# Splitting six block products of the second FFN product instead of four, and transposing fifteen row blocks by DMA

### What is the reference?

```python
# x: (8, 2048, 2048) float32; one sequence per core
def attn(x, Wq, Wk, Wv, Wo):                    # attention over the features
    q, k, v = x @ Wq, x @ Wk, x @ Wv
    s = swapaxes(q, 1, 2) @ k / sqrt(64)         # 2048 x 2048
    o = softmax(s) @ swapaxes(v, 1, 2)
    return swapaxes(o, 1, 2) @ Wo

def absmean_quant(w):                            # to -1, 0, +1
    return sign(w) * (abs(w) >= 0.7 * mean(abs(w)))

def ffn(x, w1, b1, w2, b2):                      # w1: 8192 x 2048, w2: 2048 x 8192
    h = gelu(x @ absmean_quant(w1).T + b1, approximate=False)
    return h @ absmean_quant(w2).T + b2

x = layernorm(x + attn(x))
x = layernorm(x + ffn(x))
```

### What does the change do?

- Two more block products of the second FFN product, P5 and P3, are two-level: all of P1, P7, P2, P4 and P5 in both halves, and P3 in the first half only (the last unit, `u` = 13, stays one-level). So 11 of the 14 units are two-level instead of 8. The weight sums for them are 48 chunks instead of 32: every odd group of the first FFN product does a second chunk. The sums are formed in place in `lin`, and one store writes all four pieces.
- VectorE now adds a P5 result in two places per quadrant, and the norms move: those of the upper rows into unit P3 and the last unit, those of the others to the unit after.
- For the row blocks 0 to 14, `x2` is written by two DMA transposes each, issued by SyncE, instead of by 16 transposes on TensorE and a copy by ScalarE. Block 15 goes as before.
- In the first unit of the second product three of the four evictions come before the sums for the next unit, instead of none.

```diff
@@ -267,8 +266,11 @@
         wb_slot = {"P1": 0, "P6": 5, "P7": 1, "P2": 2, "P4": 6, "P5": 4, "P3": 3}
 
 
-        l_order = ("P1", "P7", "P2", "P4")
-        two_level = lambda u: f_order[u % 7] in l_order
+        l_order = ("P1", "P7", "P2", "P4", "P5", "P3")
+        two_level = lambda u: f_order[u % 7] in l_order and u != 13
+        NC = 8 * len(l_order)
+
+        chunk_of = lambda g: g - 1 + g // 2
         NU = 14
         tf0 = [sum(14 if two_level(q) else 7 for q in range(u)) for u in range(NU)]
         vf0 = [sum(7 if two_level(q) else 4 for q in range(u)) for u in range(NU)]
...
@@ -366,22 +368,20 @@
                     elif c == 1:
                         g.wait_ge(v_xt, 8)
                     else:
-                        g.wait_ge(d_l3[c % 2], 16 * (c // 2))
+                        g.wait_ge(d_lo[c % 2], 16 * (c // 2))
                     g.dma_start(out=bass.AP(lin[c % 2], 0, [[4096, P], [2048, 2], [1, 2048]]),
                                 in_=bass.AP(w2_c, wb_slot[l_order[c // 8]] * P * NG * H + c % 8 * 2 * H,
                                             [[NG * H, P], [16 * H, 2], [1, 2 * H]])).then_inc(d_li[c % 2], 16)
 
                 l_load(0)
                 l_load(1)
-                for c in range(32):
+                for c in range(NC):
                     g.wait_ge(v_l, c + 1)
-                    o = c // 8 * 4 * P * 8192 + c % 8 * 1024
-                    g.dma_start(out=bass.AP(w2_l, o, [[8192, P], [P * 8192, 3], [1, 1024]]),
-                                in_=lout[:]).then_inc(d_lo, 16)
-                    g.dma_start(out=bass.AP(w2_l, o + 3 * P * 8192, [[8192, P], [512, 2], [1, 512]]),
-                                in_=bass.AP(lin[c % 2], 512, [[4096, P], [1024, 2], [1, 512]])
-                                ).then_inc(d_l3[c % 2], 16)
-                    if c + 2 < 32:
+                    g.dma_start(out=bass.AP(w2_l, c // 8 * 4 * P * 8192 + c % 8 * 2048,
+                                            [[16384, P], [P * 16384, 2], [1, 2048]]),
+                                in_=bass.AP(lin[c % 2], 0, [[4096, P], [2048, 2], [1, 2048]])
+                                ).then_inc(d_lo[c % 2], 16)
+                    if c + 2 < NC:
                         l_load(c + 2)
 
                 def resid(r):
...
@@ -449,6 +449,14 @@
                 def xres(s):
                     sy.dma_start(out=xz[s % 3][:], in_=rows(x_tm, s)).then_inc(d_xr[s % 3], 16)
 
+                def x2_turn(s):
+
+                    sy.wait_ge(v_xb, s + 1)
+                    for a in range(2):
+                        sy.dma_start_transpose(
+                            out=bass.AP(x2, a * 16384 + s % 2 * 8192 + s // 2 * P, [[32768, P], [H, 8], [1, P]]),
+                            in_=xb[s % 2][:, a * H:a * H + H]).then_inc(d_xt[s % 2], 16)
+
                 def qload(q):
                     if q < NQ:
                         which, j = qseq[q]
...
@@ -509,11 +519,11 @@
                     else:
                         p = l_order.index(name)
                         if hf == 0:
-                            sy.wait_ge(d_lo, 16 * 8 * (p + 1))
                             for b in range(2):
-                                sy.wait_ge(d_l3[b], 16 * 4 * (p + 1))
-                        f = {"P5": 0, "P6": 1, "P4": 2, "P7": 3}[subs[k]]
-                        piece = bass.AP(w2_l, (4 * p + f) * P * 8192, [[8192, P], [1, 8192]])
+                                sy.wait_ge(d_lo[b], 16 * 4 * (p + 1))
+                        f = {"P5": 0, "P7": 1, "P4": 2, "P6": 3}[subs[k]]
+                        piece = bass.AP(w2_l, (4 * p + f // 2 * 2) * P * 8192 + f % 2 * 512,
+                                        [[16384, P], [1024, 16], [1, 512]])
                     sy.dma_start(out=wb[c % 4][:], in_=piece).then_inc(d_wb[c % 4], 16)
 
                 def hload(l):
...
@@ -730,8 +738,6 @@
                     m.then_inc(t_y, 1)
                     if n == 3:
                         t.wait_ge(a_m, 64)
-                    if jc == 3 and s >= 1:
-                        x2_transposes(s - 1)
 
...
@@ -746,12 +752,14 @@
                 t.wait_ge(v_s, s_cnt(0, "P7"))
 
                 t.wait_ge(v_y, 61)
-                t.wait_ge(a_xc, 8)
+                for b in range(2):
+                    t.wait_ge(d_xt[b], 32 * 4)
                 product(0, "P1", 0)
                 t.wait_ge(v_xt, x_cnt(0, 0))
                 product(0, "P5", 0)
                 t.wait_ge(v_y, 62)
-                t.wait_ge(a_xc, 15)
+                t.wait_ge(d_xt[0], 32 * 8)
+                t.wait_ge(d_xt[1], 32 * 7)
                 product(0, "P1", 1)
                 x2_transposes(NB - 1)
                 t.wait_ge(v_y, 64)
@@ -759,7 +767,7 @@
                 product(0, "P6", 0)
                 t.wait_ge(a_c, 1)
                 product(0, "P2", 0)
-                t.wait_ge(a_xc, 16)
+                t.wait_ge(a_xc, 1)
                 product(0, "P2", 1)
                 t.wait_ge(v_xt, x_cnt(0, 1))
                 product(0, "P5", 1)
@@ -883,7 +891,7 @@
                         one_level(u)
                 u = NU - 1
                 for i in range(4):
-                    t.wait_ge(v_f, vf0[u - 1] + i + 1)
+                    t.wait_ge(v_f, ev(u - 1, ("11", "21", "12", "12")[i]))
                     for kg in range(4):
                         if i == 0:
                             w_ready(w0[u] + kg)
...
@@ -1130,26 +1143,34 @@
                     v.tensor_tensor(out[:], two(h_bank[name]), src[:], op=ALU.add).then_inc(v_u, 1)
 
                 l_in = lambda c, half, q: bass.AP(lin[c % 2], half * 2048 + q * 512, [[4096, P], [1024, 2], [1, 512]])
-                l_out = lambda f: bass.AP(lout, f * 1024, [[3072, P], [512, 2], [1, 512]])
+
+                def l_sum1(c):
+                    v.wait_ge(d_li[c % 2], 16 * (c // 2 + 1))
+                    v.tensor_tensor(l_in(c, 0, 0), l_in(c, 0, 1), l_in(c, 0, 0), op=ALU.subtract, saturate=False)
+
+                def l_sum3(c):
+                    v.tensor_tensor(l_in(c, 0, 1), l_in(c, 1, 1), l_in(c, 0, 1), op=ALU.subtract, saturate=False)
+
+                def l_sum2(c):
+                    v.drain()
+                    v.tensor_tensor(l_in(c, 1, 1), l_in(c, 1, 1), l_in(c, 0, 0), op=ALU.subtract, saturate=False)
+
+                def l_sum4(c):
+                    v.drain()
+                    v.tensor_tensor(l_in(c, 1, 0), l_in(c, 1, 0), l_in(c, 1, 1), op=ALU.subtract, saturate=False
+                                    ).then_inc(v_l, 1)
 
                 def l_sums(c):
-                    v.wait_ge(d_li[c % 2], 16 * (c // 2 + 1))
-                    if c >= 1:
-                        v.wait_ge(d_lo, 16 * c)
-                    v.tensor_tensor(l_out(0), l_in(c, 0, 1), l_in(c, 0, 0), op=ALU.subtract, saturate=False)
-                    v.tensor_tensor(l_in(c, 0, 1), l_in(c, 1, 1), l_in(c, 0, 1), op=ALU.subtract, saturate=False)
-                    v.drain()
-                    v.tensor_tensor(l_out(1), l_in(c, 1, 1), l_out(0), op=ALU.subtract, saturate=False)
-
-                def l_sums_late(c):
-                    v.drain()
-                    v.tensor_tensor(l_out(2), l_in(c, 1, 0), l_out(1), op=ALU.subtract, saturate=False
-                                    ).then_inc(v_l, 1)
+                    l_sum1(c)
+                    l_sum3(c)
+                    l_sum2(c)
+                    l_sum4(c)
 
                 for g in range(NG):
                     nxt = g + 1 < NG
+                    extra = chunk_of(g) + 1 if g % 2 else None
                     if g >= 1:
-                        l_sums(g - 1)
+                        l_sums(chunk_of(g))
                     v.wait_ge(t_h, h_cnt(g, "P6"))
                     v.wait_ge(a_c, g + 1)
                     if g >= 1:
@@ -1159,7 +1180,9 @@
                     add_up(ub, "P6", ua)
                     if g >= 1:
                         hsums(g - 1)
-                        l_sums_late(g - 1)
+                        if extra is not None:
+                            l_sum1(extra)
+                            l_sum3(extra)
                     else:
                         x2_sums(1, 1)
                         x2_sums(3, 0)
@@ -1171,11 +1194,15 @@
                         x2_sums(3, 1)
                     if nxt:
                         w1_add(2 * g + 2)
+                    if extra is not None:
+                        l_sum2(extra)
                     v.wait_ge(t_h, h_cnt(g, "P5"))
                     v.wait_ge(v_u, u_cnt(g, "U3"))
                     add_up(uc, "P5", uc)
                     if nxt:
                         w1_add(2 * g + 3)
+                    if extra is not None:
+                        l_sum4(extra)
                     v.wait_ge(t_h, h_cnt(g, "P4"))
                     if g >= 1:
                         v.wait_ge(a_h, a_cnt(g - 1, "21"))
@@ -1189,8 +1216,7 @@
                         w1_sums_late(g + 1)
 
                 hsums(NG - 1)
```

(89 more changed lines are left out.)

### What does the profiler show before the change?

The page is one execution under the profiler, slowest core; times in us unless marked ns, Lnnn a source line. Parts: engine busy times, 40 slices in busy tenths (PEclk is TensorE's granted clock), DMA queues, the critical chain, the costliest instruction groups (busy, mean ns, idle before and its releaser), DMA issues.

```text
span 2788.3 us, 33873 instructions; the slowest of 8 cores (2779.4 to 2788.3 us)
## 1 busy us (share of the span) xinstructions
PE 2744.0 (98%) x13048; PEld 1258.8 (45%) x13048; DVE 1546.5 (55%) x1760; ACT 846.0 (30%) x762; POOL 364.8 (13%) x290
## 2 busy tenths in 40 slices
PE   8999999999999999999999999999999999999998
PEld 4544444444444444444444444444444444444443
DVE  1321123339997866758777777777733661226614
ACT  0464545640001112234555555555510000200002
POOL 2000000000000001320000000000000480003900
PEclk9999999999999999999999999999999999999999
DMA  9999999978989987984666677666687894657953
GB/s 162 294 332 292 302 267 233 300 218 206 217 244 246 251 239 200 273 248 154 203 203 204 208 215 215 212 200 199 207 274 238 270 315 182 245 208 266 300 196 136
DMA packets 226559, 653.58 MB, mean 234 GB/s; under 512 B 12128, under 2 KB 155744, under 8 KB 174688
## 3 DMA queue, kind: packets, MB, share of 16 engines
q1 hardware_dynamic: 126144, 452.78, 49.5%
q0 software_dynamic: 34592, 118.54, 18.8%
q10 hardware_dynamic: 65664, 80.09, 10.7%
HBM read 563.31 MB, written 138.41 MB: 252 GB/s over the span
## 4 chain that ended last, share of the span: by engine, by line
PE 94%; DMA 3%; DVE 2%; issue 1%; SPq 0%; DVEq 0%; ACT 0%; POOL 0%; ACTq 0%; POOLq 0%
PE ps L740 27%; PE ps L852 14%; PE ps L815 11%; PE ps L639 8%; PE ps L701 8%; PE ps L671 8%; PE ps L659 8%; PE ps L727 5%; PE ps L571 4%; DMA w_c<-stg 2%; DMA xa<-x_ck 1%; DMA ha<-h_c 1%; SPq L517 0%; PE ps L712 0%; DVE hs L1211 0%
## 5 line engine op out<-in xcount | busy, mean ns | idle before, releaser
L815 PE MATMUL ps<-wb,ha 128*128 128x512 fp8e4 x1536 | 332.0, 379 | 0.0
L1403 ACT ACTIVATE sb<-sb 128x2048 f32<-128x2048 f32 x128 | 244.0, 1907 | 185.4 <-DMA sb<-w_t 185.4
L740 PE MATMUL ps<-xt,pq 128*128 128x512 bf16 x1024 | 231.8, 379 | 3.7 <-DVE ub L1130 1.7
L852 PE MATMUL ps<-wb,ha 128*128 128x512 fp8e4 x1024 | 227.5, 382 | 6.0 <-DVE rw L1337 6.0
L740 PE MATMUL ps<-x,pq 128*128 128x512 bf16 x1024 | 231.6, 379 | 1.4 <-ACT x L1435 1.4
L740 PE MATMUL ps<-xt,pqs 128*128 128x512 bf16 x1024 | 231.6, 379 | 1.2 <-DVE xt L1067 0.7
L815 PEld LDWEIGHTS ps<-wb,ha 128*128 128x128 bf16 x1536 | 150.3, 98 | 181.2
L727 PE MATMUL ps<-mm,xf 128*128 128x512 bf16 x1024 | 223.6, 379 | 3.5 <-DVE xz L1081 3.5
L1530 ACT ACTIVATE sqd<-rw 128x2048 bf16<-128x2048 f32 x15 | 28.7, 1910 | 639.6 <-DVE rw L1326 618.8
L639 PE MATMUL ps<-wr,gg 128*128 128x512 bf16 x1024 | 221.3, 379 | 0.8 <-DVE gg L919 0.8
L659 PE MATMUL ps<-tt,wr 128*128 128x512 bf16 x1024 | 221.2, 379 | 0.0
(11 more groups left out here) (140 smaller groups left out, 3212.3 us busy)
## 6 DMA issues: line engine op xcount, KB each, us to landing
sb<-w_t SPq DMA_DIRECT2D x128, 1024.0 KB, 11.0
qs<-w_t SPq DMA_DIRECT2D x128, 1024.0 KB, 9.0
ha<-h_c SPq DMA_DIRECT2D x28, 2048.0 KB, 13.1
wb<-w_c SPq DMA_DIRECT2D x48, 1024.0 KB, 7.3
h_c<-hst ACTq DMA_DIRECT2D x32, 1024.0 KB, 7.6
wb<-w_l SPq DMA_DIRECT2D x32, 1024.0 KB, 10.3
h_c<-hss ACTq DMA_DIRECT2D x32, 768.0 KB, 11.9
w_c<-stg SPq DMA_DIRECT2D x27, 896.0 KB, 19.7
```

Of the source, the lines that this page charges most:

```text
L740: m = t.matmul(bank(h_bank[name] + c), w1_op(g, name, k), x2_op(name, k, c), start=(opens and k == 0), stop=(k == 7), skip_group_check=not ...
L815: mmi = t.matmul(bank(2 * i + c), h[:, o:o + P], w[:, k * H + c * 512:k * H + c * 512 + 512], start=(kg == 0 and k == 0), stop=(kg == 3 an ...
L852: m = t.matmul(bank(b + j), a[:, o + k * step + j * P:o + k * step + j * P + P], w[:, k * 512:k * 512 + 512], start=(opens and k == 0), st ...
L1403: a.activation(sb[i % 4][:], sb[i % 4][:], AF.Abs, accum_out=sacc[:, i:i + 1]).then_inc(a_st, 1)
```

### How fast was the old version?

| what | before |
|---|---|
| time, median of 3 (range) | 2791.03 us (2789.72 to 2795.5) |
| the profiled execution | 2789.86 us, span 2788.3 us on its slowest core |
| spans of the cores | 2779.4 to 2788.3 us |
| TensorE, matmuls | 2744.0 us busy, 98% of the span, 13048 instructions |
| VectorE | 1546.5 us, 55% |
| ScalarE | 846.0 us, 30% |
| GpSimd | 364.8 us, 13% |
| chain that ended last | TensorE 94%, DMA 3%, VectorE 2%, issue 1% |
| DMA | 653.58 MB, mean 234 GB/s |

### What did the forecast say?

The prediction took TensorE to bound the kernel where the change acts. Savings of 15.8, 16.6 and about 5 us, together 37, gave 2791 - 37 + 4 + 6 + 1 = 2765 us, with a range of 2751 to 2790 us.

### What happened to the run time?

| what | before | after |
|---|---|---|
| time, median (range) | 2790.39 us (2789.72 to 2795.5) | 2831.06 us (2826.57 to 2836.39) |
| profiled execution | 2789.86 us | 2826.57 us |
| spans of the cores | 2779.4 to 2788.3 us | 2797.6 to 2824.7 us |
| y rows, median core (range) | 233.3 us (233.3 to 238.8) | 271.5 us (267.2 to 283.0) |
| from them to the first matmul of the first FFN product | 1.1 us | 4.3 us |

The account below looks back on a forecast made before the run.

Parts of the forecast that it names:

- Work off TensorE makes the stage shorter as long as nobody else becomes the limit: Y rows and first FFN product: TensorE is busy for all of 15 us and 400 us windows, so less work saves time.
- 15.8 us of transposes saved: Y rows: taking 240 of 256 transposes off TensorE saves 16.9 us / 256 x 240 = 15.8 us.
- 6 us taken off for the DMA load: Y rows: 6 us of the 15.8 lost to DMA engines already 0.87 busy and to less VectorE slack.
- The rival of the prediction: the y rows become DMA-bound: Y rows: slow DMA transposes add 2.5 us for each of 15 blocks, 38 us; chance of slower 0.07.
- the 7% for slower: Whole kernel: chance 0.07 of ending slower; 2824 us in the worst case, about 2797 us with half of that.
- Its other half: First FFN product: the second chunk holds up TensorE for 1 us in each of 16 groups; chance of slower 0.07.
- Three split units give 16.6 us: Second FFN product: three more two-level units, 49.8 us each instead of 55.3 us, save 16.6 us.
- the eviction wait of 6 us mostly goes: Second FFN product, first unit: the new order of evictions and sums saves about 5 us of a 6.0 us wait.
- 4 us of waits for the norms in unit P3: Unit P3, first half: norms stand between evictions that TensorE waits for, adding 4 us of new waits.

### Why was the prediction wrong?

The forecast was 2765 us, 26 us faster; measured were 2831.06 us, 41 us slower (ratio 1.0136, 1.012 to 1.0153). The main cause is that the fifteen row blocks are transposed by DMA in a stage whose DMA engines were already nearly full. On the median core the y rows went from 233.3 us to 271.5 us; with the transposes put back on TensorE and the rest of the change kept they took 233.3 and 236.8 us in two runs; with the DMA transposes as the only change they took 284.9 us, and the kernel took 2.73% longer (2873.49 to 2891.75 us against 2803.28 to 2827.39 us).

- **Work off TensorE makes the stage shorter as long as nobody else becomes the limit.** This step failed in the y rows. The DMA packets took 85.6% of 234 us there, 200 us of 16 engines; with the transposes they took 291 us. TensorE would have needed 221.2 us. The prediction read a window of 15 us with a DMA share of 0.87 and saw room; the windows of 60 us around it and behind it show 0.93 to 1.00.
- **15.8 us of transposes saved, 6 us taken off for the DMA load.** The gain was too large: the busy time of the transposes overlaps that of the matmuls beside them, and 1024 such matmuls take 221.2 us where nothing waits, 12.1 us less than the 233.3 us of the y rows. The term for the DMA load was mis-sized by far more: instead of 6 us it was 50 us (221.2 us to 271.5 us). On core 0, with y rows of 273.1 us, 39.7 us of it are waits for VectorE, and about 11 us are matmuls at the lower clock: their busy time is 232.6 us, where they took 221.3 us on the same core before; with the 221.2 us this gives 272 of the 273.1 us. In each of five waits of 4.2 to 13.3 us in the y rows the granted clock fell from 1.00 to 0.50, its lower level of 1.2 GHz, and it came back behind the wait, after 44 us in all; in the first 60 us, with TensorE all busy, it was 1.00. The Trainium skill, "TensorE: Matmul & The Clock Gate", Part 1, says that the clock of TensorE drops to 1.2 GHz after it has been idle; by that rule a late buffer is paid for twice, and the trace agrees.
- **What the transfers cost.** A block of 512 KB took 5.5 us of all 16 engines in the y rows of core 0, and 4.5 to 6.4 us as the average of each core's fifteen blocks. The Trainium skill, "Advanced Engine Details and Errata", X-Bar Transpose (TRN2), says that such transposes are as fast as regular DMAs. The runs here don't bear that out: plain copies of the same bytes, in the same 256-byte pieces to the same places, took 2.5 to 2.6 us per block, and the y rows 246.8 us.
- **The rival of the prediction: the y rows become DMA-bound.** This is what happened, and at the size it named: it put 2.5 us per block more than now, 38 us in all, and 38 us were measured. It had got only a part of the 7% for slower. Its other half, that the second chunk of weight sums holds up TensorE for 16 us, did not come: with the transposes back on TensorE and both sums kept the first FFN product took 782.2 us, as before, with VectorE busy for 336.21 of 400 us.
- **Three split units give 16.6 us, and the eviction wait of 6 us mostly goes.** The gain was too small. It was read from one group of the two-level matmuls, 227.5 us for 1024, whose busy time holds a stretch after the wait and overlaps its neighbours. Where the clock stayed full, the second FFN product kept TensorE busy for 719.14 us with eight split units and 698.36 us with eleven, 20.8 us less. The eviction wait did go, but it was replaced: the prediction had no term for loads of `h` and of weights that come late. The split units need the sums of `h` (and with them both halves of it) before their second product. With the split as the only change the waits for these sums, for `h` and for weights came to 15 and 17 us on the median core in two runs, where all waits of this stage were 7.7 us before, and TensorE was at the lower clock for 7 to 21 us. So it gained 8 to 10 us in this stage, and in the kernel as a whole nothing that can be told from zero (0.9986, 0.996 to 1.0012).
- **4 us of waits for the norms in unit P3.** No such wait shows in the traces of after or of the split alone; TensorE's waits there are for `h`, its sums and weights.
- **Not in the prediction: the cores drift apart.** The time is that of the slowest core. The median core lost 27 us, the slowest 36 us in the profiled execution, as the spans now spread over 27 us instead of 9.

Two theories of why the y rows wait were compared. That the two `xb` buffers are held too long fell: with the transposes reading elsewhere and no wait on the buffers, the y rows took 273.5 us, and the wait turned up at the loads of `x` behind them. That the transposes and the other traffic together are too much was borne out: with 18 MB less of it and all transposes kept, the y rows took 232.8 us. What stays open is how much of the loss is the DMA engines themselves and how much the order on SyncE's queue. The instructions that issue the transposes took 168 to 203 us of the y rows, the loads of `x` stand behind them, and what was left out to lighten the traffic went by that queue too; the transposes on another queue were not tried. For the engines speaks that their packets took more than the length of the y rows on every core (share 1.05 to 1.11).

It is also open why the second product is 21 us shorter in the whole change and 8 to 10 us with the split alone. The trace says where the difference lies: in the whole change TensorE's waits in this stage are 7.8 us on the median core, as before, so the 20.8 us of matmuls are gained in full; with the split alone they are twice as long. Why is not shown, and the two did not run side by side. The cores being further apart does not explain it, as they lay 30 us apart in the second run of the split alone as well.

### What carries over to other kernels?

Before moving work from TensorE to DMA, add up the packets' time of all queues in the stage, as share times its length, add that of the new transfers, priced from a trace under load, and compare the sum with the length the stage is to have afterwards. Here 200 us and 15 times 5.5 us met a stage that was to last 221 us. Once TensorE waits for several microseconds at a time, as here, the lower clock adds to it. A wait for a buffer tells where a full queue is felt; taking the wait away without taking load away only moved it.

Price an instruction from a long stretch in which nothing waits. The busy time of a small group overlaps its neighbours: it gave 66 ns for a transpose whose removal is worth 12.1 / 240 us, 50 ns, and 222 ns for a matmul that takes 216 ns.

### What did the runs show of the hardware?

- A DMA transpose of 128 x 1024 bf16 within SBUF landed after 17.0 us (median, core 0) in full traffic and after 9.4 us (core 1) with 18 MB less beside it. It came with about 1000 packets under 512 B and 2.7 us of all 16 engines (core 0); a plain copy of the same bytes in 256-byte pieces needed 1.3 us.
- The instruction that issues it holds its queue: 1.2 us at the least, 5.6 us in the median, 13.5 us at the most. With less traffic the median fell to between 2.2 and 4.1 us, and that of a plain copy was 0.8 to 1.5 us.

```profile
L456 SPq DMA_TRANSPOSE x<-xb x30: 1243/5610/13542, 1048.8 to 1304.9; - x30
```
